# Rough attention scores from the high fp16 halves alone, as two 64-row tiles, with both score banks filled and read together

**Profiler page.** One profiled execution on the slowest core, in us unless ns is written; L12 is line 12 of the kernel. 1 busy time (PEld: TensorE's weight loads), 2 busy tenths in 40 slices (PEclk: granted clock), 3 DMA queues, 4 the chain that ended last, 5 costly groups with the idle time before them and its releaser, 6 DMA issues. The chain is left out here.

```text
span 962.2 us, 16134 instructions; the slowest of 8 cores (959.9 to 962.2 us)
## 1 busy us (share of the span) xinstructions
PE 840.9 (87%) x5660; PEld 355.5 (37%) x5660; DVE 655.2 (68%) x1348; ACT 557.2 (58%) x1030; POOL 409.0 (43%) x353
## 2 busy tenths in 40 slices
PE   3688867899999999999998479868999999999796
PEld 2344323344444445444445234312223322222342
DVE  3667866788878887888766677677766666751234
ACT  2245662677777886887662037603665665556594
POOL 4523502566666665666656434220311243100263
PEclk9899987999999999999999779957999999999798
DMA  5100001000000000000000100000100012000000
GB/s 164 46 3 7 25 21 47 1 1 1 1 2 1 1 1 1 1 1 1 2 1 13 34 13 12 2 11 5 27 26 26 2 48 64 1 1 1 1 1 11
DMA packets 17518, 15.14 MB, mean 16 GB/s; under 512 B 4596, under 2 KB 13558, under 8 KB 17438
## 3 DMA queue, kind: packets, MB, share of 16 engines
q1 hardware_dynamic: 14800, 11.65, 4.4%
q10 hardware_dynamic: 2638, 2.46, 0.9%
HBM read 12.27 MB, written 0.26 MB: 13 GB/s over the span
## 5 line engine op out<-in xcount | busy, mean ns | idle before, releaser
L1026 ACT ACTIVATE exps<-banks 128x512 f32<-128x512 f32 (+1 forms) x272 | 160.8, 597 | 158.2 <-PE banks L936 156.0
L1547 POOL TENSOR_TENSOR wide_acc<-wide_acc,exps 128x512 f32<-128x512 f32 (+1 forms) x164 | 208.3, 1270 | 89.8 <-ACT exps L1481 78.3
L1115 DVE TENSOR_REDUCE cross_mpart<-banks 128x1 f32<-128x400 f32 (+1 forms) x256 | 138.2, 571 | 73.0 <-PE banks L913 71.0
L1579 DVE TENSOR_REDUCE wide_mpart<-banks 128x1 f32<-128x400 f32 (+1 forms) x256 | 139.0, 572 | 56.6 <-PE banks L1359 44.3
L1481 ACT ACTIVATE exps<-banks 128x512 f32<-128x512 f32 (+1 forms) x208 | 123.3, 597 | 78.4 <-PE banks L1381 66.8
L1393 PE MATMUL banks<-exps,values 128*64 128x256 f32 (+1 forms) x832 | 136.2, 406 | 0.0
L950 PE MATMUL banks<-exps,values 128*32 128x256 f32 (+1 forms) x832 | 129.8, 392 | 0.2 <-ACT cross_oT L1034 0.2
L1380 PE MATMUL banks<-wide_Q,keys 128*128 128x256 f16 (+1 forms) x416 | 103.9, 276 | 2.6 <-issue 1.8
L1381 PE MATMUL banks<-wide_Q,wide_whole 128*128 128x256 f16 (+1 forms) x416 | 103.5, 276 | 0.0
L1359 PE MATMUL banks<-keys,wide_Q 128*128 128x400 f16 (+1 forms) x256 | 83.7, 356 | 20.2 <-DVE wide_mpart L1579 13.7
L479 POOL TENSOR_TENSOR keys<-cross_raw,cross_hi 128x512 f16<-128x512 f32 (+1 forms) x32 | 30.2, 947 | 150.0 <-ACT cross_hi L472 149.6
(11 more groups left out here) (231 smaller groups left out, 1205.3 us busy)
## 6 DMA issues: line engine op xcount, KB each, us to landing
moe_whole<-in_moe_w SPq DMA_DIRECT2D x16, 256.0 KB, 3.0
wide_whole<-in_ctx ACTq DMA_DIRECT2D x1, 768.0 KB
wide_whole<-in_ctx SPq DMA_DIRECT2D x1, 768.0 KB
wide_whole<-in_wide_wk ACTq DMA_DIRECT2D x1, 512.0 KB, 3.9
wide_whole<-in_wide_wv ACTq DMA_DIRECT2D x1, 512.0 KB, 7.0
queries_apart<-room SPq DMA_DIRECT2D x32, 16.0 KB, 1.8
room<-in_wide_wq SPq DMA_DIRECT2D x1, 512.0 KB, 3.5
wide_wo<-in_wide_wo SPq DMA_DIRECT2D x1, 512.0 KB, 3.9
```

Of the source, the lines that this page charges most:

```text
L1026: nc.scalar.activation(P[0:kn[kt], (g * STEPS + s) % 8].rearrange("p j q -> p (j q)"), psB[0:kn[kt], s % 2], ACT.Exp, scale=SCALE).then_in ...
L1115: nc.vector.tensor_reduce(mpart[:, t, j, part:part + 1], k.ps[:, score_banks[ch % AB], 0:cuts[part + 1] - cuts[part]], AX.X, ALU.max).then ...
L1547: nc.gpsimd.tensor_tensor(out[0:kn[t]], out[0:kn[t]], exps_of(p, t)[0:kn[t]], ALU.add).then_inc(p_summed, 1)
L1579: nc.vector.tensor_reduce(mpart[:, t, 1 - i, part:part + 1], k.ps[:, SCORE_BANKS[ch % AB], 0:cuts[part + 1] - cuts[part]], AX.X, ALU.max). ...
```

**Old kernel.**

- time, median of 3 runs: 965.0 us (964.02 to 965.38)
- profiled execution, slowest core: span 962.2 us (cores 959.9 to 962.2)
- TensorE matmul busy: 840.9 us (87%)
- VectorE busy: 655.2 us (68%)
- ScalarE busy: 557.2 us (58%)
- GpSimd busy: 409.0 us (43%)
- rough score matmuls (line 1359): 256, 356 ns each, 83.7 us
- their maxima (line 1579): 256, 572 ns each, 139.0 us
- where the rough scores run: 141 to 484 us

**Task.**

```python
def _L0_xattn_ref(x, context, Wq, Wk, Wv, Wo, bo):
    HEADS, DIM_HEAD = 16, 64
    q = (x @ Wq).reshape(B, N, HEADS, DIM_HEAD).transpose(0, 2, 1, 3)        # N = 256 rows
    k = (context @ Wk).reshape(B, M, HEADS, DIM_HEAD).transpose(0, 2, 1, 3)  # M = 1601 rows
    v = (context @ Wv).reshape(B, M, HEADS, DIM_HEAD).transpose(0, 2, 1, 3)
    sim = jnp.einsum('bhid,bhjd->bhij', q, k) * DIM_HEAD ** (-0.5)
    attn = jax.nn.softmax(sim, axis=-1)
    out = jnp.einsum('bhij,bhjd->bhid', attn, v)
    return out.transpose(0, 2, 1, 3).reshape(B, N, INNER) @ Wo + bo
...
x = _layernorm(x + _L0_attn_ref(x, ...))                # 16 heads of 8
x = _layernorm(x + _L0_xattn_ref(x, ctx_1024, ...))     # 16 heads of 64: here
x = _layernorm(x + _L0_ffn_ref(x, ...))
x = _layernorm(x + _L1_attn_ref(x, ...))
x = _layernorm(x + _L1_xattn_ref(x, ctx_1024, ctx_1024, ...))
x = _layernorm(x + _L1_ffn_ref(x, ...))                 # 8 experts
```

**Modification.** The 16 chunks of one bank each become 8 units of two matmuls. A unit covers one query tile and one cut of keys for both heads: head 0 on partitions 0 to 63 into the first score bank, head 1 on partitions 64 to 127 into the second. Each matmul contracts over its 64 high-half rows only; the low half of the keys no longer enters the rough scores. TensorE begins a unit when VectorE has read both banks of the unit before; VectorE reads the two banks one after the other in its unit. The list of units has 8 "A" in it for each pair of heads where it had 16.

```diff
-    CA = HB * QT * 4
-    AB = len(SCORE_BANKS)
-    back = [AB if i >= AB else CA - max(j for j in range(CA) if j % AB == i) + i for i in range(CA)]
+    CA = QT * 4
...
     def chunk_of(ch):
 
-        return ch // (QT * 4), ch // 4 % QT, ch % 4
+        return ch // 4, ch % 4
...
-                    if due(n + 1 - back[ch]):
-                        pe.wait_ge(s_free, n + 1 - back[ch])
-                    i, t, part = chunk_of(ch)
+                    if due(2 * n):
+                        pe.wait_ge(s_free, 2 * n)
+                    t, part = chunk_of(ch)
                     a, z = cuts[part], cuts[part + 1]
-                    nc.tensor.matmul(k.ps[:, SCORE_BANKS[ch % AB], 0:z - a], Q1[:, p % 4, i, t * 128:t * 128 + 128], K1[:, p % 4, i, a:z],
-                                     start=True, stop=True, skip_group_check=True).then_inc(s_full, 1)
+                    for i in range(HB):
+                        r = slice(i * DQ, (i + 1) * DQ)
+                        nc.tensor.matmul(k.ps[:, SCORE_BANKS[i], 0:z - a], Q1[r, p % 4, i, t * 128:t * 128 + 128], K1[r, p % 4, i, a:z],
+                                         start=True, stop=True, skip_group_check=True).then_inc(s_full, 1)
...
-                    dve.wait_ge(s_full, n + 1)
-                    i, t, part = chunk_of(ch)
-                    nc.vector.tensor_reduce(mpart[:, t, 1 - i, part:part + 1], k.ps[:, SCORE_BANKS[ch % AB], 0:cuts[part + 1] - cuts[part]],
-                                            AX.X, ALU.max).then_inc(s_free, 1)
+                    t, part = chunk_of(ch)
+                    for i in range(HB):
+                        dve.wait_ge(s_full, 2 * n + i + 1)
+                        nc.vector.tensor_reduce(mpart[:, t, 1 - i, part:part + 1], k.ps[:, SCORE_BANKS[i], 0:cuts[part + 1] - cuts[part]],
+                                                AX.X, ALU.max).then_inc(s_free, 1)
```

**Forecast.** TensorE, busy for all 50.00 us from 300 to 350 us, was taken to set the pace. From 965 us, -2 for narrow pairs, +4 for the opening and +4 for steady-stage waits gave 971 us, range 951 to 983.

**Effect.** The edit cost 3.4% of the run time.

The changed kernel is slower by 3.4%: the ratio to the kernel before is 1.0343, 95% interval 1.0324 to 1.0363, which is about 998 us against 965.2 us.

What follows compares the result with a forecast made beforehand.

Steps and rivals of the forecast that it cites:

- +4 us for the coupling in the steady stage: Steady stage: VectorE's bursts must be done half a pair earlier; at 83% load this adds +4 us of waits.
- The wait for both banks in the opening: Opening: fill and read alternate, about 0.6 us more for each of seven pairs, +4 us on the path.
- the term of -2 us: TensorE's 64-row pairs: 0.33 to 0.38 us against 0.36, switches of shape included; about -2 us over some 120 pairs.
- strongest way to a faster kernel: TensorE's row tiles need no switch and halve the pair: 21 us off, 8 given back, 952 us; faster given 0.32.

**Why the prediction was wrong.**

**The main cause, which the prediction did not have: the places in the list.** The two matmuls of a pair became one unit, and the list of units has 8 rough-score units for a pair of heads where it had 16. All other work is spread around them, so its places moved as well. The first scores of each pair of heads now come behind one more unit of TensorE. VectorE takes the scores ahead of its other work. At the head of a pair of heads it waits 3.06 us for them where it waited 0.71, and over the six heads from 190 to 330 us 23.8 us where it waited 4.9. TensorE in its turn waits for VectorE (13.5 us in that stretch, before 3.7) and for GpSimd's sum (4.6, before none). With the changed kernel left as it is, and only the old 16 places given back with every second one empty, the ratio falls from 1.0343 to 1.0087: 2.6 of the 3.4% are the places. That the places cost this is shown by that run; that they cost it through VectorE's late start is read from the traces. The prediction took the list as given and added up costs of a unit.

**The step that failed: +4 us for the coupling in the steady stage.** On core 4 the 15 pairs of heads after the first took 22.2 us more. The prediction reasoned from VectorE's load of 83% from 300 to 350 us, where TensorE had no idle time. From 200 to 250 us TensorE was busy for 46.6 of 50 us even before the change, so there were waits to lengthen. The mean load said nothing on when the work came: VectorE's busy time did not rise at all, and still both engines waited. The rows of one pair of heads show this, before and after, both at full clock:

```profile
185.49:208.05 22.56, 21.25 (x142) 9.88 (x140) 19.07 (x36) 16.98 (x34) 15.19 (x12) 1.00 0.01 1
```

```profile
194.27:218.96 24.69, 20.61 (x142) 9.03 (x141) 18.59 (x35) 16.81 (x34) 15.18 (x12) 1.00 0.01 2
```

(Columns: time, then busy PE, PEld, DVE, ACT, POOL, then the granted clock.) TensorE does 0.64 us less and the pair of heads takes 2.13 us longer.

**The wait for both banks in the opening: right.** Forecast was +0.6 us for each of seven refills. A pair took 1.66 us against 1.18, and VectorE stood still for 0.60 us in each; its 16 reads lasted from 141.66 to 154.34 us on core 1, 12.68 us against 9.36, so +3.3 us against the +4 forecast. Letting each matmul wait for its own bank alone brought 1.18 us back. But the opening and the first pair of heads lost more than that: from the first rough score to the end of the first pair core 4 took 51.7 us against 44.1. The other 4.3 us, which the prediction did not have, come with a longer time at half clock (mean granted clock 0.51 against 0.88 from 155 to 170 us); they were not tried apart. In the whole kernel this wait is the small cause: without it the changed kernel went from 1.0343 to 1.0268; with the old places in the list the ratio is 1.0087 with the wait and 1.0069 without, and those two intervals overlap.

**The narrow matmuls: the term of -2 us was right in kind.** Two 64-row matmuls run together (0.34 us for both, the length of one), but entering and leaving their shape costs. With 16 single narrow matmuls a pair of heads, each cost 0.12 us more than a full-width one (25.04 against 23.06 us where TensorE was busy throughout). In pairs the two effects cancel: with the old places in the list, the same pair of heads took 22.99 against 23.06 us, and the three pairs of heads in which TensorE was busy throughout in both kernels took 72.14 against 72.16 us together. So the gain was some 1 us at most (an estimate: 16 times 0.07), and not the 21 us of halved columns. The prediction's strongest way to a faster kernel, row tiles without a cost for the switch, did not come about. The Trainium skill, page "TensorEngine Tiling (Array Packing)", section "Key Properties", says that different tiles can load weights and multiply in parallel and that a change of the tiling mode drains TensorE; this case agrees with the first (the two weight loads of a pair fill 0.10 us together, its two matmuls 0.34 us, each the length of one). The 0.12 us for a visit of one matmul fit the second; the drain by itself is not seen in the trace.

**The clock, left out of the sum.** In four pairs of heads of the changed kernel on core 4 the granted clock fell from full speed (2.4 GHz) to the lower level (1.2 GHz) for a few microseconds. One of them has a mean of 0.88 and lasts longest of all after the first; the same stretch of work before was at 1.00:

```profile
244.63:273.53 28.90, 24.14 (x142) 10.08 (x142) 19.18 (x35) 16.88 (x33) 15.02 (x12) 0.88 0.00 1
```

It took 28.90 us, against 24.69 for about the same work at 1.00. TensorE had stood still for 1.77 us until 240.06 us, waiting for the maxima; from 242 to 248 us its clock was 0.50, though it was busy for all 6.00 us, and VectorE's longest wait (6.17 us) lies there. Idle time does not bring the clock down each time: the pair of heads of 24.69 us had 4.1 us of it and stayed at 1.00. The four pairs of heads have means of 0.88 to 0.95. If what each took above the same pair of heads in the kernel in which each matmul waits for its own bank alone (25.40, 25.59, 24.00 and 26.03 us, at 0.95 to 1.00) is counted, that is 6.9 us of the 31 on core 4; this is an estimate, since waits differ too. That the clock adds to the loss is read from the traces, not isolated: making each rough matmul twice, 22 us of columns, made the kernel 11 us slower and left three pairs of heads at 0.94. The pairing with full-width matmuls, which has nearly the same waits and keeps TensorE busier, took 2.4% and not 3.4%, and has only two pairs of heads below 1.00; the clock is the likely reason, but it was not tested by itself. With the old places every pair of heads after the first is at 1.00 again on core 4, but not on core 5 of that run, the slowest (0.93 from 240 to 290 us).

**What stays open.** Which of the moved units does the damage, the first scores or the sum for GpSimd, was not tried apart. With 16 places, the fill in pairs and each bank read at a place of its own the ratio was 1.0519, so the result depends on more than the count of places. Why one core is at half clock longer than the others, which makes up most of what the old places leave (976.7 us on it, 963.3 to 967.8 on the rest), is open too.

**What to carry to other kernels.**

When a change merges units of a hand-made schedule, compare where every other unit lands before costing the merged one: here the places cost 2.6%, and the merged wait 0.2 to 0.75%. Leave empty places if need be, and look at the first item that a consumer takes out of turn. A mean load of 83% was no measure of slack here; the wait at one point of each round was.

**What the runs showed of the hardware.**

Two 64-row, 128-column fp16 matmuls on different halves of the rows and in different banks run fully together: 0.34 us for both. But a visit to the narrow shape between full-width matmuls costs about 0.12 us, so that for 400 columns (0.17 to 0.18 us) a pair gains nearly nothing (72.14 against 72.16 us in three pairs of heads) and a single one loses (25.04 against 23.06 us for 16). Less work on TensorE can come with a lower clock: with 0.6 us less matmul time than before in a pair of heads at full clock, the mean clock of core 4 over the kernel went from 0.942 to 0.927. And TensorE can be busy throughout and at half clock: the granted clock was 0.50 from 242 to 248 us, in which it was busy for 6.00 us, after it had stood still for 1.77 us until 240.06.
